# A four-layer graph-attention stack: the start and the step to the second layer are queued in another order, and the transposed adjacency is read as a second input

**Profiler page.** The page is one execution under the profiler, slowest core; times in us unless marked ns, Lnnn a source line. Parts: engine busy times, 40 slices in busy tenths (PEclk is TensorE's granted clock), DMA queues, the critical chain, the costliest instruction groups (busy, mean ns, idle before and its releaser), DMA issues.

```text
span 275.8 us, 4826 instructions; the slowest of 8 cores (267.9 to 275.8 us)
## 1 busy us (share of the span) xinstructions
PE 206.8 (75%) x1635; PEld 131.5 (48%) x1635; DVE 217.1 (79%) x572; ACT 109.9 (40%) x173; POOL 142.5 (52%) x144
## 2 busy tenths in 40 slices
PE   6186898979889999779894968970377685468692
PEld 6133566646423345445462735440076573239682
DVE  3729695649853589999999687677899979989971
ACT  1034575431013446556552453313044644225451
POOL 5800032360603246688669277196595855539590
PEclk9659999999855599999999795997559999555999
DMA  5992000001221011000000000000000000000011
GB/s 131 295 336 61 0 0 2 2 0 40 54 54 30 0 36 27 0 2 0 4 2 0 2 0 2 0 1 0 0 2 0 1 0 4 0 0 0 0 42 38
DMA packets 8472, 8.06 MB, mean 29 GB/s; under 512 B 2048, under 2 KB 7424, under 8 KB 8448
## 3 DMA queue, kind: packets, MB, share of 16 engines
q1 hardware_dynamic: 8448, 7.75, 9.8%
HBM read 5.65 MB, written 0.52 MB: 22 GB/s over the span
## 4 chain that ended last, share of the span: by engine, by line
DVE 33%; PE 32%; POOL 14%; issue 12%; ACT 4%; DMA 2%; SPq 1%; POOLq 1%; DVEq 0%
POOL adj_sb L1344 10%; DVE junk L1057 9%; DVE p_lo L1073 6%; PE bank L712 5%; PE bank L506 4%; PE bank L540 3%; PE bank L512 3%; DMA w_v<-in_v 2%; DVE hn L920 2%; DVE mx L1065 2%; PE bank L574 2%; PE bank L498 2%; PE bank L575 2%; PE bank L701 1%; DVE hn L918 1%
## 5 line engine op out<-in xcount | busy, mean ns | idle before, releaser
L1296 POOL TENSOR_TENSOR p_lo<-p 128x704 f16<-128x704 f32 (+1 forms) x35 | 51.4, 1485 | 54.1 <-ACT p L799 54.1
L1057 DVE CUSTOM_DVE_ANT_0 junk<-bank,mask_a 128x512 bf16<-128x512 f32 x80 | 51.6, 684 | 8.4 <-PE bank L540 7.6
L799 ACT ACTIVATE p<-bank 128x1024 f32<-128x1024 f32 (+1 forms) x48 | 42.4, 883 | 36.6 <-PE bank L575 24.3
L701 PE MATMUL bank<-v,adj_sb 128*128 128x129 f32 x256 | 38.8, 312 | 10.4 <-ACT adj_sb L824 10.4
L1344 POOL TENSOR_TENSOR adj_sb<-adj_sb,mask_t 128x512 f32<-128x512 f32 x28 | 36.5, 1334 | 15.7 <-DVE adj_sb L1167 15.7
L701 PEld LDWEIGHTS bank<-v,adj_sb 128*128 128x128 f32 x256 | 35.8, 221 | 13.9 <-ACT adj_sb L824 6.7
L1073 DVE TENSOR_TENSOR p_lo<-p 128x320 f16<-128x320 f32 (+2 forms) x42 | 32.8, 788 | 2.6 <-ACT p L799 2.6
L824 ACT ACTIVATE adj_sb<-adj_sb,s_slope 128x512 f32<-128x512 f32 x32 | 22.9, 721 | 26.6 <-POOL adj_sb L1344 26.6
L1128 DVE CUSTOM_DVE_ANT_0 junk_g<-s_all,mask_a 128x512 bf16<-128x512 f16 x32 | 28.9, 938 | 1.4 <-ACT s_all L840 1.4
L574 PE MATMUL bank<-mask_t,ident_b 128*128 128x512 bf16 x64 | 26.6, 415 | 0.7 <-issue 0.7
L575 PE MATMUL bank<-st_q,st_k 97*128 97x512 f16 x64 | 27.0, 422 | 0.0
(11 more groups left out here) (164 smaller groups left out, 408.6 us busy)
## 6 DMA issues: line engine op xcount, KB each, us to landing
adj_sb<-in_adj SPq DMA_DIRECT2D x8, 512.0 KB, 11.2
x_sb<-in_x SPq DMA_DIRECT2D x2, 256.0 KB, 3.5
st_k<-high SPq DMA_DIRECT2D x16, 32.0 KB, 1.9
st_q<-high SPq DMA_DIRECT2D x16, 32.0 KB, 1.9
out<-x_sb SPq DMA_DIRECT2D x2, 256.0 KB, 2.3
w_v<-in_v SPq DMA_DIRECT2D x4, 64.0 KB, 6.5
st_k<-low SPq DMA_DIRECT2D x8, 32.0 KB, 1.9
st_q<-low SPq DMA_DIRECT2D x8, 32.0 KB, 1.9
```

The costliest lines, as they stand in the source:

```text
L701: last = pe.matmul(bank[:, bk, col:col + VW], p_gat[:, s % 4, tile_cols(n)], values[:, kt], start=first, stop=(kt == T - 1), skip_group_ch ...
L799: act.activation(p32[:, at, 0:width], flat, ACT.Exp, scale=scale).then_inc(exp_done, 1)
L1057: dve.tensor_tensor_reduce(junk[:, use_no("S1", layer, u, t, kh) % WK], bk, mask_a[:, hf * HT + t, cols_of(kh)], 1.0, -3.0e38, ALU.add, AL ...
L1296: pool.tensor_tensor(p_lo[:, at, cols], p32[:, at, cols], p_hi[:, at, cols], ALU.subtract)\
```

**Timings so far.**

| what | us |
|---|---|
| time, median of 3 runs | 277.2 (275.39 to 278.02) |
| profiled execution: span of its slowest core (its own time is not recorded apart) | 275.8 |
| spans of its eight cores | 267.9 to 275.8 |
| busy: DVE, PE | 217.1 (79%), 206.8 (75%) |
| busy: POOL, ACT | 142.5 (52%), 109.9 (40%) |
| HBM read | 5.65 MB, of it the adjacency 8 x 512 KB |

**Computes.**

```
h = relu(layernorm(x));  x = x + L0(h)     # one head, width 64
h = relu(layernorm(x));  x = x + L1(h)     # four heads of width 32, output product and bias
h = relu(layernorm(x));  x = x + L2(h)     # GAT: additive scores, gate, inner layernorm, elu
h = relu(layernorm(x));  x = x + L3(h)     # GAT

L0:  e = (h Ws) (h Wt)^T;  alpha = softmax(where(adj > 0, e, -9e15));  out = alpha (h Wc)
L1:  per head  s = Q K^T / sqrt(32);  out = softmax(where(adj != 0, s, -inf)) V;  then out Wo^T + bo
```

**Patch.** The first weights are no longer scaled on DVE: ACT applies the factor when it reads the product (Copy with a scale), and DVE forms the low part as product times factor minus high part. Each projection's low part is now an item of its own (QL, VL) that can stand later in the list than its product, and five products are held in banks of their own. The transposes of the layer norm's rows wait for one tile each. The transposed adjacency (made on the host) is read as a second input of 4 MB, its first half into the space of p32 behind the first four row blocks of adj, its second half over those four blocks once they are masks; ACT makes mask_t from it with Relu(BIG - BIG adj), and the products that add the mask use minus the identity. In the step from layer 0 to 1, FOLD and FOLD2 move into layer 0, the 24 WARM products are spread over four places, and two products that stood in the first steps of layer 1 (V and QK of the second half) move ahead of it. The diff, cut:

```diff
-L1_BEFORE = ((3, ("LN", 1, 0)), (5, ("NR", 1, 0)), (6, ("T", 1, 0)), (7, ("QK", 1, 1, 0)), (8, ("QK", 1, 0, 0)))
+L1_BEFORE = ((3, ("LN", 1, 0)), (6, ("NR", 1, 0)), (7, ("T", 1, 0)), (8, ("QK", 1, 1, 0), ("QL", 1, 1, 0)),
+             (9, ("QK", 1, 0, 0), ("QL", 1, 0, 0)))
...
-    put(("LN", 0, 0), ("LN", 0, 1), ("CONST",), ("NR", 0, 0), ("T", 0, 0), ("NR", 0, 1), ("MASK", 0))
-    put(("QK", 0, 1, 0), ("T", 0, 1), ("QK", 0, 0, 0), ("MASK", 1), ("QK", 0, 1, 1))
-    for t in range(HT):
-        put(*s1(0, 0, t, 0, 1))
-        put(("TURN", t))
-        if t + 2 < HT:
-            put(("MASK", t + 2))
-    put(("MX", 0, 0), ("V", 0, 0), ("M", 0, 0), ("QK", 0, 0, 1), ("MASK", HT))
+    put(("LN", 0, 0), ("LN", 0, 1), ("NR", 0, 0), ("T", 0, 0), ("QK", 0, 0, 0), ("QK", 0, 1, 0))
+    put(("NR", 0, 1), ("MASK", 0), ("SET1",), ("QL", 0, 0, 0), ("T", 0, 1), ("QK", 0, 1, 1), ("MASK", 1))
+    put(*s1(0, 0, 0, 0), ("MASK", 2), *s1(0, 0, 1, 0), ("TURN", 0, 0), *s1(0, 0, 2, 0), ("TURN", 0, 1), ("MASK", 3))
+    put(*s1(0, 0, 3, 0), ("TURN", 0, 2), *s1(0, 0, 0, 1), *s1(0, 0, 1, 1), ("TURN", 0, 3), *s1(0, 0, 2, 1))
+    put(("V", 0, 0), *s1(0, 0, 3, 1))
+    put(("MX", 0, 0), ("QK", 0, 0, 1), ("QL", 0, 1, 0), ("M", 0, 0), ("QL", 0, 1, 1), ("VL", 0, 0), ("QL", 0, 0, 1))
+    put(("MASK", HT))
...
-    beside[1] += [("V", 0, 1)]
+    beside[1] += [("V", 0, 1), ("VL", 0, 1)]
     for i in range(HT):
         beside[2 * i] += s1(0, 1, i, 0, 1)
         beside[2 * i] += [("MASK", HT + i + 1)] if i + 1 < HT else [("MX", 0, 1)]
-        beside[2 * i + 1] += [("TURN", HT + i)]
+        beside[2 * i + 1] += [("TURN", 1, i)]
     beside[T - 1] += [("M", 0, 1)]
     beside[3] += [("CONST1",)]
+    beside[T + 1] += [("FOLD",)]
+    beside[T + 2] += [("FOLD2",)]
     for later, *items in L1_BEFORE:
         beside[T + later] += items
-    for t in range(HT):
-        beside[T + 9 + t // 2] += s1(1, 0, t, 0)
+    for t in range(2):
+        beside[T + 10] += s1(1, 0, t, 0)
...
-    put(("LN", 1, 1), ("V", 1, 0), *s1(1, 1, 0, 0), *s1(1, 1, 1, 0), ("WARM", 18), ("NR", 1, 1), ("FOLD",),
-        ("T", 1, 1), ("SHIFT",), ("FOLD2",))
-    put(*s1(1, 1, 2, 0), *s1(1, 1, 3, 0), ("QK", 1, 1, 1))
+    put(("LN", 1, 1), ("V", 1, 0), *s1(1, 0, 2, 0), *s1(1, 0, 3, 0), ("WARM", 8, 3), ("VL", 1, 0), *s1(1, 1, 0, 0))
+    put(("WARM", 6, 3), ("NR", 1, 1), ("T", 1, 1), ("WARM", 4, 3), *s1(1, 1, 1, 0), ("QK", 1, 1, 1), ("SHIFT",), ("V", 1, 1))
     for t in range(HT):
         put(*s1(1, 0, t, 1))
-    put(("WARM", 6), ("MX", 1, 0), ("M", 1, 0))
-
-
-    waiting = [x for t in range(HT) for x in s1(1, 1, t, 1)] + [("MX", 1, 1)]
+    put(("QK", 1, 0, 1), *s1(1, 1, 2, 0), ("WARM", 6, 3), ("MX", 1, 0), ("QL", 1, 1, 1), ("M", 1, 0))
+    put(("VL", 1, 1), ("QL", 1, 0, 1))
+
+
+    waiting = s1(1, 1, 3, 0) + [x for t in range(HT) for x in s1(1, 1, t, 1)] + [("MX", 1, 1)]
...
-    beside[1] += [("V", 1, 1)]
-    beside[2] += [("QK", 1, 0, 1)]
...
+HELD_BANK = {("QK", 0, 1, 0): 3, ("QK", 0, 1, 1): 4, ("QK", 1, 1, 1): 4, ("V", 1, 1): 6, ("QK", 1, 0, 1): 5}
+ROTATED = [item for item in WORK if item not in HELD_BANK]
...
+        turned_in = (p32[:, 0:4].bitcast(I32), adj_sb[:, 0:HT])
+        turned_in = [a.rearrange("p a (b c) -> p (a b) c", c=HALF) for a in turned_in]
...
+            def load_turned(hf):
+                for i in range(HT):
+                    rows = adj_turned[2 * i * P:2 * (i + 1) * P, cols_of(hf)].rearrange("(t p) c -> p t c", p=P)
+                    sp.dma_start(turned_in[hf][:, 2 * i:2 * i + 2], rows).then_inc(turn_in[hf][i], 16)
+
+            for hf in range(2):
+                for k in range(hf * HT, hf * HT + HT):
+                    sp.dma_start(adj_sb[:, k], adj[k * P:(k + 1) * P, :]).then_inc(adj_in[k], 16)
+                if hf == 0:
+                    load_turned(0)
+            sp.wait_ge(masked, HT)
+            load_turned(1)
...
                 bk = take("T", layer, hf)
-                pe.wait_ge(ln_ready, nth("NR", layer, hf))
                 for n in range(HT):
+                    pe.wait_ge(ln_ready, HT * (nth("NR", layer, hf) - 1) + n + 1)
                     last = pe.transpose(bk[:, tile_cols(n)], hn[:, hf * HT + n], ident_f[:])
...
-                pe.wait_ge(consts, layer + 1)
+                if layer == 0:
+                    pe.wait_ge(w0_in[("q0", "k0")[i]], 16)
+                else:
+                    pe.wait_ge(w_in[1], 16 * 5)
...
-            def turn_mask(k):
-                bk = take("TURN", k).bitcast(BF16)
-                pe.wait_ge(masked, k + 1)
-                for t in range(T):
-                    last = pe.transpose(bk[:, tile_cols(t)], mask_a[:, k, tile_cols(t)], ident_b[:])
-                last.then_inc(wk_full, 1)
...
-                    pe.wait_ge(qk_ready, max(nth("QK", 0, 0, u), nth("QK", 0, 1, kh)))
+                    pe.wait_ge(qk_ready, nth("QL", 0, 0, u))
+                    pe.wait_ge(hi_ready, nth("QK", 0, 1, kh))
...
+                    pe.wait_ge(qk_ready, max(nth("QL", 0, 1, kh) for kh in range(2)))
+                    pe.wait_ge(qk_ready, nth("QL", 0, 0, hf))
                     pe.wait_ge(m_row, nth("M", 0, hf))
                     pe.wait_ge(turned_out, hf * HT + HT)
-                    pe.matmul(dst, ident_b[:], mask_t[:, kt, cols_of(hf)], start=True, stop=False)
+                    pe.matmul(dst, minus_b[:], mask_t[:, kt, cols_of(hf)], start=True, stop=False)
...
+                    if s == 0:
+                        pe.wait_ge(qk_ready, nth("QL", 1, 1, 1))
+                    if s == 1:
+                        pe.wait_ge(v_lo, nth("VL", 1, 1))
+                        pe.wait_ge(qk_ready, nth("QL", 1, 0, 1))
...
-                act.activation(dst[:, cols_of(hf)], bk, ACT.Copy).then_inc(hi_ready, 1)
+                act.activation(dst[:, cols_of(hf)], bk, ACT.Copy, scale=SPLIT).then_inc(hi_ready, 1)
...
-            def mask_out(k):
-                bk = full("TURN", k).bitcast(BF16)
-                act.activation(mask_t[:, :, tile_cols(k)], bk.rearrange("p (t c) -> p t c", t=T), ACT.Copy)\
-                    .then_inc(turned_out, 1)
+            def mask_out(hf, i):
+                act.wait_ge(turn_in[hf][i], 16)
+                act.wait_ge(idents, 1)
+                act.activation(mask_t[:, 2 * i:2 * i + 2, cols_of(hf)], turned_in[hf][:, 2 * i:2 * i + 2], ACT.Relu,
+                               bias=big_col[:], scale=-BIG).then_inc(turned_out, 1)
...
-            def constants():
-
-                dve.wait_ge(w_in[0], 16 * 3)
-                for name in ("q0", "k0"):
-                    dve.tensor_scalar(w_sb[name][:], w_sb[name][:], SPLIT, None, ALU.mult)
-                dve.tensor_scalar(w_sb["v0"][:], w_sb["v0"][:], VSCALE, None, ALU.mult).then_inc(consts, 1)
-
-            def scale_weights1():
-                dve.wait_ge(w_in[1], 16 * 5)
-                for name in ("q1", "k1"):
-                    dve.tensor_scalar(w_sb[name][:], w_sb[name][:], SPLIT, None, ALU.mult)
+            def fold_inputs():
                 dve.wait_ge(w_in[2], 16 * 9)
                 dve.tensor_scalar(w_s2[:, 0:2], w_sb["a2"][:], w_sb["gammac2"][:], None, ALU.mult)
                 dve.tensor_scalar(w_s2[:, 2:4], w_sb["a2"][:], w_sb["betac2"][:], None, ALU.mult)
+                dve.wait_ge(w_in[1], 16 * 5)
                 dve.tensor_scalar(w_sb["v1"][:], w_sb["v1"][:], VSCALE, None, ALU.mult).then_inc(consts, 1)
...
+            def rest(dst, product, scale, high):
+                return dve.scalar_tensor_tensor(out=dst, in0=product, scalar=scale, in1=high, op0=ALU.mult,
+                                                op1=ALU.subtract)
+
             def low_qk(layer, i, hf):
                 bk = full("QK", layer, i, hf)
                 cols = cols_of(hf)
                 dve.wait_ge(hi_ready, nth("QK", layer, i, hf))
                 if layer == 1:
-                    dve.tensor_tensor(low1[i][:, cols], bk, high1[i][:, cols], ALU.subtract).then_inc(qk_ready, 1)
+                    rest(low1[i][:, cols], bk, SPLIT, high1[i][:, cols]).then_inc(qk_ready, 1)
...
-    arrays = {"adj": np.ascontiguousarray(adj)} | {k: np.ascontiguousarray(v) for k, v in weights.items()}
+    arrays = {"adj": np.ascontiguousarray(adj), "adj_turned": np.ascontiguousarray(np.asarray(adj).T)} | {k: np.ascontiguousarray(v) for k, v in weights.items()}
```

More of the change, by code:

```diff
@@ L196 @@
 SCHEDULE = make_schedule()
-ON_WORK_BANKS = ("FOLD", "T", "QK", "V", "TURN", "S1", "M", "OT", "WO", "SB", "SA", "SC", "FOLD2")
+ON_WORK_BANKS = ("FOLD", "T", "QK", "V", "S1", "M", "OT", "WO", "SB", "SA", "SC", "FOLD2")
 WORK = [item for item in SCHEDULE if item[0] in ON_WORK_BANKS]
@@ L253, in tile_cols, with build @@
     return slice(t * P, (t + 1) * P)
-def build(nc, x, adj, w, out):
+def build(nc, x, adj, adj_turned, w, out):
     with ExitStack() as ctx:
@@ L270, in build @@
         ident_b = sb("ident_b", [P, P], BF16)
+        minus_b = sb("minus_b", [P, P], BF16)
         ident_h = sb("ident_h", [P, P], F16)
```

(105 more changed lines are left out.)

6 lines of the change are left out of this document (1 added, 5 removed).

**Forecast.** The change was taken to act on two stretches no engine fills, the opening and the step to layer 1. Sum: 277.2 - 6 - 0.5 - 4 = 266.7 us; predicted 266 us, 259 to 273 in 8 of 10 cases.

**After the run.** The kernel now needs 0.96% more time.

The changed kernel takes 278.38 us (median of 20 runs) against 276.33 us for the kernel before (20 runs beside it). The ratio is 1.0096, 95% interval 1.0063 to 1.013: it is slower by about 1%, where 266 us were forecast. The profiled execution took 277.88 us; its slowest core (core 3) has a span of 276.1 us, the eight cores 266.7 to 276.1 us. In some runs the cores of one die take longer at a lower granted clock; the ratios in this document leave such runs out and are therefore not the quotients of the medians, and of the profiles only that of the kernel before without 18 warming products is of such a run.

A forecast was written before the change was run, and what follows sets the result against it.

The forecast's parts named there:

- Layer 0, forecast as 0.5 us gained: First half of layer 0: 1.5 us from dropped turns and weight scalings, less 1 us for DVE at later weights.
- Opening, forecast as 6 us gained: Up to layer 0's first key product: starts at about 24 us instead of 30.48 us, 6 us gained.
- The 2.5 us given to the mask's turns: Opening: four mask turns, each a PE, ACT, PE round between the row maxima, leave the queue, 2.5 us.
- forecast to land near 20 us: Opening: first inputs, four blocks and the transposed half, 4.7 MB, need 15 to 19 us, landing just ahead of the maxima.
- Step to layer 1, forecast as 4 us gained: Step ending at about 83 us: splitting 3.99 and 2.67 us of warming products and moving the fold gives 4 us.
- The stretch at a granted clock of 0.50 (1.2 GHz), forecast as no gain: Stretch after the step to layer 1: PE-bound at granted clock 0.50, no gain counted; two projections only change places.
- The rest, forecast as unchanged: Rest of layers 1 to 3: unchanged and keeps its length.
- The way to the other side: 4 MB land at half rate, ACT and DVE wait, layer 0 some 14 us more, kernel 281 us; slower: 0.07.

**Why the forecast of 266 us was wrong.**

The main cause of the outcome is one wait on DVE. The change puts 4 MB of transposed adjacency into the SP queue ahead of the weights of layers 1 to 3, and leaves the item in which DVE scales those weights three steps into layer 0. DVE reaches it at 33.8 to 36.0 us and stands there, 3.2 to 5.8 us on each of the eight cores, until the last weight that it needs has landed, at 38.6 to 40.8 us. The PE stands with it (5.1 us on the slowest core), and runs on at the lower clock for a while. Layer 0, from its first to its last product that adds the mask ("mask product"), grows from 28.3 us to between 31.4 and 34.1 us. With that item moved five steps later the wait was gone, layer 0 took 26.9 to 27.9 us and the kernel 0.987 of the time before, not 1.010. With the second input left out and all else as changed, the wait was gone as well, at 0.988.

The wait also levels the cores: before, the six cores whose records are whole reached the first mask product of layer 1 at 74.8 to 83.0 us, after the change at 81.0 to 82.9 us, so an earlier start was waited away. On the slowest cores of the two profiles the first mask product comes 4.3 us earlier, layer 0 is 5.6 us longer, the step to layer 1 is 1.3 us shorter and what follows 0.4 us longer, which leaves the two spans about equal (275.8 and 276.1 us). That the time rose by 1%, and did not only stay, fits the wait, since the slowest of eight late cores is what counts; this last step is argued, not shown.

The wait is about half of the miss: taking it away is worth some 6 us (estimated from the ratios 1.0096 and 0.9871), and the forecast was missed by 12 us. The other half lies mostly in the gains forecast for the opening and the step.

Point by point:

- **Layer 0, forecast as 0.5 us gained.** The forecast named the mechanism, weights that land later and DVE at their use, but took 1 us for it. This is the term that failed: the wait measured 3.2 to 5.8 us, and layer 0 is longer than with the wait taken away by still more on every core with whole records, which fits the granted clock behind it (0.50 from 41 to 46 us on the slowest core). The rate was right: about 310 GB/s was assumed, and the slices at full load show 296 to 312. What was left out is SP's own order and pace: SP waits 4.5 us for four masks before it issues the second half of the transposed adjacency, and then takes from 21.03 to 36.18 us to get to w_betac, the last weight that the item needs, some of its issues lasting 2 to 3.4 us. How much of the delay is the 4.5 us is not shown; the DMA engines were busy 0.95 of that time. The Trainium skill, "DMA: Bandwidth & Descriptors", section "Anatomy of one DMA — SWDGE (gpsimd) path", says that a semaphore is waited for on the issuing sequencer, before dispatch; it describes transfers issued by GpSimd, and the trace agrees for SP, with those 4.5 us on SP ahead of everything that stands behind. The same page of the Trainium skill, section "Queues, rings and completion order", says that descriptors are consumed in ring order on each DMA engine, though a later one may finish its write first. That fits a load of 0.5 KB that is issued behind the 4 MB and the other weights of its layer and lands at 39.9 us, though no run here shows the ring order by itself.
- **Opening, forecast as 6 us gained.** On the slowest core it was 4.3 us (first mask product at 30.48, then 26.14 us), so the number looks nearly right, but that is luck: it was read from one core. The other cores of the kernel before began at 23.8 to 29.6 us, and the changed ones at 25.3 to 27.0. On the three cores whose DVE had waited 0.5 to 1.7 us for the first weights (1, 3 and 4), the changed kernel began 2.7 to 5.2 us earlier; on the other three with whole records (2, 5 and 7) it began 0.7 to 2.0 us later. The 2.5 us given to the mask's turns did not come: with the turns back on the PE in the new order the first mask product came at 24.6 to 25.3 us, earlier than with the loaded transpose. That transpose was forecast to land near 20 us, ahead of its use; the last of its first half was taken up by ACT at 21.61 us on the slowest core, and with the value projection of layer 0's first half in a bank of its own the PE stood 4.16 us for ACT on the slowest core, and ACT had been held up behind that load.
- **Step to layer 1, forecast as 4 us gained.** It gained about 0.5 us (23.4, then 22.9 us). The step that failed was to take 3.99 us of warming products on the chain of waits as time that spreading them gives back. Taken out of the kernel before, they changed the time by a ratio of 1.0025 (0.9985 to 1.0064): the PE then waits for DVE, and the clock falls to 0.50. The fold of the weights of layers 2 and 3 was a real cost: moved alone into layer 0, it shortened the step by 1.6 to 2.7 us and lengthened layer 0 by 0.7 us, at 0.988 (0.978 to 0.997) of the time. The changed kernel has that too, but it also puts two more projections into the step and starts its first projection a step later, and its step is 1 to 2 us longer than with the fold moved alone. Which of the two gives back how much was not separated.
- **The stretch at a granted clock of 0.50 (1.2 GHz), forecast as no gain.** That was right in sum on the slowest cores. The granted clock from 83.0 to 97.5 us rose from 0.50 to 0.87, but from 97.5 to 180 us it fell from 0.94 to 0.88; the low stretch moved. It need not be there: with the fold alone moved, five of the eight cores kept 1.00 in the first 10 us of layer 1 and took some 5 us less from there to the end.
- **The rest, forecast as unchanged.** From the last output product of layer 1 to the end (it starts at 175.9 us before and 176.5 us after) it is 99.9 us before and 99.6 us after on the slowest cores.
- **The way to the other side** (the 4 MB land at half the rate, and ACT and DVE stand for them) had the right kind of wait, and one of its two places: DVE for the weights. ACT, the other, waited 0.8 us for the second transposed half. It took a transfer rate of half for it, which was not needed.

**What to carry to other kernels.**

Before bytes are put into a queue, list what stands behind them and where an in-order engine first asks for it: a tile of 0.5 KB that only a later layer needs can hold up every core for 3 to 6 us, and here it was enough to move the item that asks for it five steps later. Issuing the small loads first was not tried. A filler on the chain of waits says who was busy, not what would be gained without it, so look for what the engine would wait for next, and for what its clock does meanwhile. Where eight cores run the same program, read a stretch on several of them before sizing a gain from the slowest.

**What was not expected of the hardware.**

Identical openings differed by 6.7 us between cores of the kernel before (first mask product at 23.8 us on core 5, 30.5 us on core 4); from that product to the end of the core it was 244.1 to 245.3 us on all six with whole records. On core 4 the weights landed late, the PE stood idle for over 5 us, and the granted clock from 8.3 to 24 us was 0.67; on core 5 it stood idle for 0.33 us and the clock was 1.00. The timeline, core 4 and then core 5:

```profile
12.34 1.12 PE L498 MATMUL bank<-ident_f,hn 128*128 128x128 f32 x4 [5.22 <-DVE hn L918]
...
14.23 2.04 PE L506 MATMUL bank<-h_t,w_k 128*128 128x512 f32 x2 [0.78 <-ACT h_t L763]
```

```profile
8.09 0.66 PE L498 MATMUL bank<-ident_f,hn 128*128 128x128 f32 x4 [0.33 <-DVE hn L918]
...
9.53 1.10 PE L506 MATMUL bank<-h_t,w_k 128*128 128x512 f32 x2 [0.78 <-ACT h_t L763]
```

The same projection (two passes) took 2.04 us on core 4, at the lower of the clock's two levels (1.2 GHz), and 1.10 us on core 5, at the upper one (2.4 GHz). A 64 KB load also took SP 3.38 us to issue on core 3 of the changed kernel, at 21.03 us with the DMA engines fully busy, and 0.43 us at 36.80 us, when their share had fallen to 0.60.
